# Four layers on eight cores: the grid summand of an FP4 rounding moves from SBUF to PSUM

### What is the reference?

```python
def fp4_quant_dequant(x):            # grid 0, 0.5, 1, 1.5, 2, 3, 4, 6
    xb = x.reshape(shape[:-1] + (shape[-1] // BLOCK, BLOCK))
    scale = jnp.max(jnp.abs(xb), axis=-1, keepdims=True) / 6.0
    scale = jnp.maximum(scale, jnp.float32(1e-12))
    xn = xb / scale
    idx = jnp.searchsorted(_MID, jnp.abs(xn))
    q = _GRID[idx] * jnp.sign(xn) * scale
    return q.reshape(shape)

gate = fp4_linear(x, w_gate)         # x: 512 rows of 128 on each core
y = fp4_linear(x, w_up)              # 352 columns
h = jax.nn.silu(gate) * y
return fp4_linear(h, w_down)         # rounds h as well
```

### What does the change do?

The summand of x (`xp`) and of the product tiles (`hp`), two SBUF tensors, become parts of PSUM banks that are free at that time. The difference of product tiles 0 to 2 moves from GpSimd to VectorE, where it follows the add; that of tile 3 was there already. Two groups of TensorE's dummy matmuls go to another bank.

```diff
@@ GpSimd
             def requantise_h(t):
-                pool.wait_ge(h_v[t], 7)
-                nc.gpsimd.tensor_tensor(hn[t][:, :], hn[t][:, :], hp[t][:, :], ALU.subtract).then_inc(h_g[t], 1)
-                pool.wait_ge(h_g[t], 2)
+                pool.wait_ge(h_v[t], 8)
                 nc.gpsimd.tensor_tensor(blocks(hv[t][:, :]), blocks(hn[t][:, :]), spread(hsc[t][:, :]),
                                         ALU.mult).then_inc(h_g[t], 1)
@@ VectorE, quantise_x
+                grid = bank[B_BANK[u]][:, 0:c.stop - c.start]
                     if step == 4:
-                        ins = nc.vector.tensor_single_scalar(xp[s][:, c].bitcast(I32), xn[s][:, c].bitcast(I32), EXP_MASK,
+                        ins = nc.vector.tensor_single_scalar(grid.bitcast(I32), xn[s][:, c].bitcast(I32), EXP_MASK,
                                                              ALU.bitwise_and)
                     if step == 5:
-                        ins = nc.vector.tensor_scalar(xp[s][:, c], xp[s][:, c], 1.0, MAGIC, ALU.max, ALU.mult)
+                        ins = nc.vector.tensor_scalar(grid, grid, 1.0, MAGIC, ALU.max, ALU.mult)
                     if step == 6:
-                        ins = nc.vector.scalar_tensor_tensor(xn[s][:, c], xn[s][:, c], HALF_DOWN, xp[s][:, c], ALU.mult, ALU.add)
+                        ins = nc.vector.scalar_tensor_tensor(xn[s][:, c], xn[s][:, c], HALF_DOWN, grid, ALU.mult, ALU.add)
                     if step == 7:
-                        ins = nc.vector.tensor_tensor(xn[s][:, c], xn[s][:, c], xp[s][:, c], ALU.subtract)
+                        ins = nc.vector.tensor_tensor(xn[s][:, c], xn[s][:, c], grid, ALU.subtract)
@@ VectorE, round_h (a tile)
+                grid = bank[UP_BANK[t]][:, 0:FF]
...
-                        ins = nc.vector.tensor_scalar(hp[t][:, :], hp[t][:, :], 1.0, MAGIC, ALU.max, ALU.mult)
+                        ins = nc.vector.tensor_scalar(grid, grid, 1.0, MAGIC, ALU.max, ALU.mult)
                     if step == 2:
-                        ins = nc.vector.scalar_tensor_tensor(hn[t][:, :], hn[t][:, :], HALF_DOWN, hp[t][:, :], ALU.mult, ALU.add)
+                        ins = nc.vector.scalar_tensor_tensor(hn[t][:, :], hn[t][:, :], HALF_DOWN, grid, ALU.mult, ALU.add)
+                    if step == 3:
+                        ins = nc.vector.tensor_tensor(hn[t][:, :], hn[t][:, :], grid, ALU.subtract)
...
-            def regrid_h(t):
-                dve.wait_ge(h_v[t], 7)
-                nc.vector.tensor_tensor(hn[t][:, :], hn[t][:, :], hp[t][:, :], ALU.subtract).then_inc(h_g[t], 1)
@@ VectorE, the list at the end
-            round_h(0, 0, 3)
-            round_h(1, 0, 3)
+            round_h(0, 0, 4)
+            round_h(1, 0, 4)
             hidden(2, 0, 4)
             hidden(3, 0, 4)
-            round_h(2, 0, 3)
-            round_h(3, 0, 3)
-            regrid_h(3)
+            round_h(2, 0, 4)
+            round_h(3, 0, 4)
             rescale_h(3)
@@ TensorE
-            keep_warm(6, UP_BANK[0])
+            keep_warm(6, G_BANK[0])
             h_transpose(0)
             pe.wait_ge(h_v[1], 1)
-            keep_warm(5, UP_BANK[1])
+            keep_warm(5, G_BANK[1])
```

More of the change, by code:

```diff
@@ L168, in build @@
         xn = both("xn", [P, SEQ])
-        xp = both("xp", [P, SEQ])
         xq = both("xq", [P, SEQ])
@@ L181, in build @@
         hn = tiles("hn", [P, FF])
-        hp = tiles("hp", [P, FF])
         ham = tiles("ham", [P, FF // QB])
@@ L926, in round_h @@
                         dve.wait_ge(h_g[t], 1)
-                        ins = nc.vector.tensor_single_scalar(hp[t][:, :].bitcast(I32), hn[t][:, :].bitcast(I32), EXP_MASK,
+                        ins = nc.vector.tensor_single_scalar(grid.bitcast(I32), hn[t][:, :].bitcast(I32), EXP_MASK,
                                                              ALU.bitwise_and)
@@ L931, in round_h @@
                     if step == 1:
-                        ins = nc.vector.tensor_scalar(hp[t][:, :], hp[t][:, :], 1.0, MAGIC, ALU.max, ALU.mult)
+                        ins = nc.vector.tensor_scalar(grid, grid, 1.0, MAGIC, ALU.max, ALU.mult)
                     if step == 2:
-                        ins = nc.vector.scalar_tensor_tensor(hn[t][:, :], hn[t][:, :], HALF_DOWN, hp[t][:, :], ALU.mult, ALU.add)
+                        ins = nc.vector.scalar_tensor_tensor(hn[t][:, :], hn[t][:, :], HALF_DOWN, grid, ALU.mult, ALU.add)
+                    if step == 3:
+                        ins = nc.vector.tensor_tensor(hn[t][:, :], hn[t][:, :], grid, ALU.subtract)
                     ins.then_inc(h_v[t], 1)
-            def regrid_h(t):
-                dve.wait_ge(h_v[t], 7)
-                nc.vector.tensor_tensor(hn[t][:, :], hn[t][:, :], hp[t][:, :], ALU.subtract).then_inc(h_g[t], 1)
             def rescale_h(t):
-                dve.wait_ge(h_g[t], 2)
+                dve.wait_ge(h_v[t], 8)
                 nc.vector.tensor_tensor(blocks(hv[t][:, :]), blocks(hn[t][:, :]), spread(hsc[t][:, :]),
@@ L1232, in h_transpose @@
             def h_transpose(t):
-                pe.wait_ge(h_g[t], 3)
+                pe.wait_ge(h_g[t], 2)
                 for j, (f, n) in enumerate(FCH):
```

### What does the profiler show before the change?

The page is one execution under the profiler, slowest core; times in us unless marked ns, Lnnn a source line. Parts: engine busy times, 40 slices in busy tenths (PEclk is TensorE's granted clock), DMA queues, the critical chain, the costliest instruction groups (busy, mean ns, idle before and its releaser), DMA issues.

```text
span 119.1 us, 1702 instructions; the slowest of 8 cores (116.9 to 119.1 us)
## 1 busy us (share of the span) xinstructions
PE 85.8 (72%) x519; PEld 53.1 (45%) x522; DVE 100.3 (84%) x164; ACT 62.7 (53%) x191; POOL 78.1 (66%) x105
## 2 busy tenths in 40 slices
PE   6569999681799775674587875972995597789470
PEld 4237888430555351241132262640993365347170
DVE  5625688999969999999999999984999799999900
ACT  4404677299627957576644533735266654224161
POOL 2700448695895997878987774499916632685941
PEclk9999999999558999999965699999679859999999
DMA  3694120001101000000000000000000000000011
GB/s 98 97 279 150 47 53 22 6 0 37 43 23 32 3 6 3 0 0 0 0 0 0 0 0 0 6 0 0 3 0 0 0 3 0 6 0 0 0 43 45
DMA packets 3513, 2.98 MB, mean 25 GB/s; under 512 B 688, under 2 KB 3248, under 8 KB 3504
## 3 DMA queue, kind: packets, MB, share of 16 engines
q1 hardware_dynamic: 3504, 2.87, 9.5%
HBM read 1.82 MB, written 0.26 MB: 17 GB/s over the span
## 4 chain that ended last, share of the span: by engine, by line
DVE 41%; PE 20%; issue 19%; ACT 7%; POOL 5%; DMA 5%; SPq 1%; POOLq 1%; DVEq 0%
PE bank L1018 20%; DVE bank L783 10%; DVE hh L791 8%; DMA mat<-in_mats 5%; DVE hp L932 3%; DVE hn L934 3%; ACT av L469 2%; POOL rstd L350 2%; DVE ham L914 2%; POOL ve L348 2%; DVE hv L910 1%; DVE xn L891 1%; DVE xsc L887 1%; DVE rec L866 1%; DVE hri L919 1%
## 5 line engine op out<-in xcount | busy, mean ns | idle before, releaser
L340 POOL TENSOR_TENSOR pp<-hh,crep 128x512 f32<-128x512 f32 x31 | 39.2, 1271 | 12.5 <-DVE hh L791 11.6
L791 DVE TENSOR_TENSOR_SCAN hh<-av,bank 128x512 f32<-128x512 f32 x32 | 38.6, 1208 | 0.0
L469 ACT ACTIVATE av<-bank,asc 128x255 f32<-128x255 f32 x64 | 26.8, 473 | 18.8 <-PE bank L1018 18.6
L1018 PE MATMUL bank<-du,sel 128*128 128x256 bf16 x104 | 20.0, 312 | 13.7 <-DVE hh L791 13.6
L783 DVE TENSOR_TENSOR bank<-bank,brep 128x512 f32<-128x512 f32 x32 | 21.7, 679 | 4.1 <-PE bank L1018 4.1
L1018 PEld LDWEIGHTS bank<-du,sel 128*128 128x128 bf16 x104 | 8.4, 106 | 27.4 <-DVE hh L791 19.5
L1018 PE MATMUL bank<-pp,red 128*32 128x256 f32 x128 | 11.3, 436 | 1.4 <-DVE pp L800 1.4
L1018 PE MATMUL bank<-idle 128*128 128x512 bf16 (+1 forms) x39 | 9.9, 390 | 1.3 <-DVE idle L714 1.2
L1018 PE MATMUL bank<-x2T,wmix 128*128 128x128 f32 (+1 forms) x36 | 7.8, 379 | 2.1 <-ACT x2T L582 2.1
L1018 PEld LDWEIGHTS bank<-x2T,wmix 128*128 128x128 f32 x36 | 6.6, 252 | 3.3 <-ACT x2T L582 2.7
L311 POOL TENSOR_TENSOR part<-rest,part 128x256 bf16<-128x256 f32 x4 | 2.6, 669 | 6.9 <-ACT part L482 6.9
(11 more groups left out here) (162 smaller groups left out, 179.5 us busy)
## 6 DMA issues: line engine op xcount, KB each, us to landing
du<-part SPq DMA_DIRECT2D x24, 32.0 KB, 1.9
mat<-in_mats SPq DMA_DIRECT2D x1, 640.0 KB, 7.7
wq<-in_wq SPq DMA_DIRECT2D x1, 560.0 KB, 6.6
out_rows<-yo SPq DMA_DIRECT2D x4, 64.0 KB, 1.5
first<-in_first SPq DMA_DIRECT2D x1, 229.0 KB, 2.6
mat<-in_mats SPq DMA_DIRECT2D x1, 128.0 KB, 5.4
first<-in_first SPq DMA_DIRECT2D x1, 128.0 KB, 5.3
mat<-in_mats SPq DMA_DIRECT2D x1, 64.0 KB, 2.5
```

The source lines that it names most:

```text
L340: nc.gpsimd.tensor_tensor(seqs(pp[i % NH][:, :]), seqs(hh[i % NH][:, :]), slots(crep, i), ALU.mult).then_inc(read_g, 1)
L469: ins = nc.scalar.activation(a[:, k, 1:SEQ], dt[:, k, 1:SEQ], ACT.Exp, scale=asc[:, g:g + 1])
L791: nc.vector.tensor_tensor_scan(hh[i % NH][:, :], av[i % NB][:, :], bank[U_BANK[i % NU_BANK]][:, :], 0.0, ALU.mult, ALU.add).then_inc(state ...
L1018: return nc.tensor.matmul(o, lhsT, rhs, start=start, stop=stop, **kw)
```

### What were the times without the change?

| | before |
|---|---|
| time, median of 3 runs | 120.65 us |
| the profiled execution's own time | 120.9 us |
| its span (slowest core, core 0) | 119.1 us |
| spans of the 8 cores | 116.9 to 119.1 us |
| VectorE busy | 100.3 us (84%) |
| TensorE busy | 85.8 us (72%) |
| GpSimd busy | 78.1 us (66%) |
| ScalarE busy | 62.7 us (53%) |

### What was predicted before the run?

VectorE was taken to bound the last 26 us. Product tile pairs +0.37 and -0.30 and x +0.2 summed to about +0.25 us, giving 120.8 us, between 119.8 and 121.8, with 0.93 for within 2%.

### What happened to the run time?

Slower: a run takes 0.81% more time than it did.

| | before | after |
|---|---|---|
| time, median of 20 runs each | 120.84 us | 121.97 us |
| lowest and highest | 120.37, 122.39 us | 120.93, 122.60 us |
| runs over 121.7 us | 3 of 20 | 11 of 20 |
| ratio after/before, 95% interval | | 1.0081 (1.0051 to 1.0111) |
| the profiled run: its own time, its span | 120.9, 119.1 us | 122.27, 120.5 us |

The kernel became 0.8% slower, about 1.0 us (0.0081 x 120.84; the two medians are 1.1 us apart). The runs fall into two groups: the 9 of after up to 121.6 us have a middle of 121.19, the 11 above 121.7 one of 122.39. Both versions have both groups; after has more of the upper one. Because the ratios leave out runs of a kernel that lie over 1.5% above its fastest, or in which one die as a whole was slower, I give the counts beside them; counts and medians take every run.

What follows compares the result with a forecast made beforehand.

Steps and rivals of the forecast that it cites:

- VectorE bounds the stage: Last 26 us: VectorE hardly pauses from 101.04 us to its last scaling's end at 113.04; the rest follows in 6 us.
- Operations with all operands in SBUF wait for GpSimd, those with one in PSUM do not: VectorE's grid operations: the SBUF add took 1.01 us around a GpSimd multiply, a similar product with one PSUM operand 0.51.
- The operations' prices in PSUM: Product tiles on VectorE, start to start: mask 0.50, scale 0.54, add 0.55, difference 0.55, together 2.14 us a tile.
- First pair of product tiles +0.37 us, second pair -0.30, x +0.2: VectorE: first pair 3.91 to 4.28 us, second 4.58 to 4.28; x's unit 0 mask and scale lose the short form.
- What x's second unit saves ends in a wait for the first product tile's SiLU: x's unit 1 on VectorE: its saving was claimed to end in that wait, so the sum had no term for it.
- The work that leaves GpSimd is off the path; TensorE gets tiles 0 to 2 a little sooner: Product tiles 0 to 2: the three differences leaving GpSimd are off the path; no term in the sum.
- Half clock in the last products only as a rare way to end over 2% slower, with a chance of 0.04, at 123.3 us: Tail: TensorE idles longer before last transposes, last products take twice their time, PSUM operations cost 0.6 us and more.

### Why was the prediction wrong?

The prediction said 120.8 us, 0.25 us more than before (119.8 to 121.8, 0.93 for within 2%). The time was 121.97 us, outside the range, though within 2%. The step that failed is that the sum had no term for TensorE's clock in the last products.

**The main cause.** On some core, in some runs, TensorE's clock falls to half just before the last transposes or as they begin, and that core ends 1.6 us later (7.70 instead of 6.1 us after VectorE's last scaling). With the change this is more frequent: 11 of 20 runs were over 121.7 us where 3 of 20 were before. In each of the 11, one to four of the eight cores stood at 119.9 us or more, and in the other nine none did. Five more dummy matmuls in the changed kernel, with VectorE's operations untouched, gave 120.94 us in two sets of runs and no run over 121.7 in 24. Two fewer in the kernel before, with nothing of the change, gave 122.16 us and 10 of 12. With enough dummies on both sides the change costs 0.4 us. So of the 1.0 us about 0.4 is left without the half clock at the end (VectorE's rows show 0.3 of it), and the other 0.6 is that half clock.

**Why the gap grew.** The difference of tile 2 now runs on VectorE right behind its add, and GpSimd has only the multiply left, which ended at 110.98 us, 1.82 us before VectorE ended at 112.80. Before, GpSimd's multiply of tile 2 ended at 111.53 and VectorE at 113.04, 1.51 us later. Only two dummies stand between the two groups of transposes that wait for these, and the 0.31 us more became idle time, 0.83 instead of 0.52 us.

**What is not shown is that this gap is what made half clock more frequent.** The two fewer dummies show that more idle time can do it. But with the product tiles' summand alone in PSUM, which has the gap of 0.83 us, 4 of 10 runs were over 121.7 us, beside 10 of 35 of the kernel before; with x's summand alone in PSUM, with the gap of 0.52 us, it was 7 of 12. So the 0.25 us by which x's part moves this stage may matter as much as the gap, or chance made the 7, and the runs do not decide.

Point by point:

- *VectorE bounds the stage.* Right for the product tiles: it has no wait inside either pair of tiles in both versions.
- *Operations with all operands in SBUF wait for GpSimd, those with one in PSUM do not.* The half that the sum needed is right: in-place scale and add take 0.53 and 0.52 us each time, where they took 0.83 to 1.01 inside a GpSimd operation. For the scale this is seen directly, as it still begins inside a GpSimd multiply. No add of a product tile does so any more; there the nearest row is the gate times up product with one operand in PSUM, which before the change began at 106.46 inside a GpSimd multiply (106.11 to 106.89) and took 0.46. As a rule it was too wide. The block maximum, a reduction with its one input in SBUF, began at 106.97 inside a GpSimd multiply that ran to 107.43 and took its usual 0.52. The Trainium skill, on the page "SBUF — State Buffer" (Who interferes with whom), says that VectorE and GpSimd share one pair of SBUF ports, held for a whole instruction. By it VectorE needs the pair for a second SBUF input or for a single-input operation in its two-port form, and never for a reduction. The rows agree, at 0.52 us for the reduction and 1.01 for the add.
- *The operations' prices in PSUM.* Forecast 0.50, 0.54, 0.55, 0.55 from start to start, 2.14 us a tile; measured from one mask to the next 2.10 (100.73 to 102.83). The mask went from 0.28 to 0.51 us at 352 columns and from 0.28 to 0.41 at 256. The Trainium skill's page "VectorE: DVE Perf Modes" (Why PSUM operands drop a tier) says that an operand in PSUM leaves an fp32 operation no faster form than the plain one, and this trace agrees, with the mask at nearly twice its time.
- *First pair of product tiles +0.37 us, second pair -0.30, x +0.2.* Measured +0.31, -0.25 and +0.25: 0.3 us in all, 0.25 forecast.
- *What x's second unit saves ends in a wait for the first product tile's SiLU.* Right where the gate and up products ran at half clock: 4.46 to 4.47 us from unit 0's scaling to the first product before and after, with the wait up from about 0.36 to 0.75. That the same half clock can cost a core 0.9 us up to the first mask (8.34 us against 7.47) was in no term, but both versions have it.
- *The work that leaves GpSimd is off the path; TensorE gets tiles 0 to 2 a little sooner.* Nothing on the path waits for the end of tile 2, so its earlier end was put at nothing. But its distance from tile 3 sets how long TensorE idles before the last transposes, which went from 0.52 to 0.83 us.
- *Half clock in the last products only as a rare way to end over 2% slower, with a chance of 0.04, at 123.3 us.* This is the step that failed. The mechanism was named, but as a rare event beyond the range, and the sum had no term for TensorE's clock in the last products. It is a matter of chance in every run, before the change too, and more of it shifts the median: about 0.6 of the 1.0 us. The price is 1.6 us on the core it hits, and PSUM operations took 0.51 to 0.53 us, not the 0.6 that the 123.3 counted in; the longest of 20 runs was 122.60 us.

What stays open: which part of the change brings the half clock more often, the longer gap or the 0.25 us shift. No variant was run that keeps the product tiles' difference on VectorE with the summand in SBUF, and none that leaves the first two groups of dummies in their old bank.

### What carries over to other kernels?

When a tail has dummy matmuls to hold TensorE's clock, their number is tuned to the gaps between the other engines' results; a change that moves one of two results needs the gap recomputed, and an earlier one can lengthen it. Here two dummies fewer, with nothing else changed, moved the long runs from 10 of 35 to 10 of 12, and five more took them all away from the changed kernel. Judge such a change by counts of long runs and by cores of several runs, not by one profile, and compare variants with enough dummies on both sides. An operation on the bounding engine that is delayed by GpSimd can be freed by a PSUM operand, but pay for the lost short form: here 0.28 became 0.51 us at 352 columns, which gave back all that was freed.

### What did the runs show of the hardware that was not expected?

- On core 1 after the change the clock fell although TensorE was never idle for more than 1.01 us at a stretch in the 3 us before: gaps of 1.01 and 0.83 us with three transposes and two dummies between them, clock 1.00 until 112.8 us and 0.50 from 112.9. In the same run, core 5 had gaps of 1.50 and 0.83 us and kept its full clock. So the length of the gaps alone does not decide. The Trainium skill's page "TensorE: Matmul & The Clock Gate" (What's actually happening) says that TensorE's activity is watched on a schedule of its own, which does not restart with the kernel. That would make this a matter of chance for each core. The spread over cores and runs agrees with it.
- Every core with the slow tail, seven in all over three kernels, also had its eight gate and up products at 8.88 to 8.89 us in sum (a sum over parts at either clock), where other cores had 7.6 to 8.9. With two dummies fewer in the kernel before, all five cores with such a sum had the slow tail, and none of the other three. Cores with 8.88 and a fast tail are common too, 3 of 8 in the profile before. The two stages may be linked through the clock; no run here tests it.
- Two dummy matmuls fewer, 0.42 us of TensorE's time behind which nothing waited, made a kernel 0.75% slower.
